# Softmax attention by pairs of heads, with unnormalised split probabilities, in place of attention by single heads with normalised ones

**Profiler page.** The page is one execution under the profiler, slowest core; times in us unless marked ns, Lnnn a source line. Parts: engine busy times, 40 slices in busy tenths (PEclk is TensorE's granted clock), DMA queues, the critical chain, the costliest instruction groups (busy, mean ns, idle before and its releaser), DMA issues. The chain is left out here.

```text
span 2713.3 us, 64830 instructions
## 1 busy us (share of the span) xinstructions
PE 2014.6 (74%) x15627; PEld 1449.0 (53%) x15627; DVE 2233.4 (82%) x8251; ACT 1681.9 (62%) x4616; POOL 1735.2 (64%) x2408
## 2 busy tenths in 40 slices
PE   2329997584328998038868999999999999995887
PEld 2319886363318888016654555555555555553565
DVE  5427999686435999579999999999999999996897
ACT  3215553453215554246548899999999999894564
POOL 5765777003774777335537888888888788884555
PEclk9999998796559999569989999999999999998999
DMA  5134443402133443520005655555555555563000
GB/s 180 53 83 123 129 132 98 136 0 109 53 81 113 128 128 115 169 70 0 0 1 106 133 136 133 134 137 135 134 132 136 132 132 136 133 135 71 16 20 27
DMA packets 703425, 272.50 MB, mean 100 GB/s; under 512 B 560020, under 2 KB 688852, under 8 KB 702468
## 3 DMA queue, kind: packets, MB, share of 16 engines
q1 hardware_dynamic: 680628, 229.75, 34.3%
q0 software_dynamic: 17408, 35.82, 4.1%
q10 hardware_dynamic: 5200, 4.84, 0.6%
HBM read 59.31 MB, written 44.24 MB: 38 GB/s over the span
## 5 line engine op out<-in xcount | busy, mean ns | idle before, releaser
L2169 ACT ACTIVATE p_prob<-p_neg,p_neg_max 128x256 f32<-128x256 f32 x1024 | 508.4, 501 | 4.0 <-DVE p_neg_max L2062 3.6
L1032 POOL DMA_INDIRECT results_by_token<-p_e_result,p_e_slot x288 | 284.0, 986 | 156.7 <-DVE p_e_result L975 80.2
L2062 DVE CUSTOM_DVE_ANT_0 p_neg<-p_s_ps,top_bias 128x256 f32<-128x256 f32 x1024 | 381.1, 407 | 0.0
L718 POOL DMA_INDIRECT rows_by_expert<-p_r_z,p_r_target x256 | 247.6, 967 | 125.0 <-issue 104.7
L2073 DVE SCALAR_TENSOR_TENSOR p_parts<-p_prob,p_scaled_inverse,p_parts 128x256 f16<-128x256 f32 x512 | 313.8, 652 | 0.0
L2261 POOL TENSOR_TENSOR p_parts<-p_prob,p_parts 128x512 f16<-128x512 f32 x256 | 296.8, 1160 | 0.0
L2291 PE MATMUL p_o_ps<-p_probT,p_val 128*128 128x256 f16 x1024 | 281.8, 275 | 15.0 <-DMA p_probT<-p_parts 9.8
L869 PE MATMUL p_e_o_ps<-p_w,p_e_hT 128*128 x2304 | 281.4, 275 | 0.7 <-ACT p_e_hT L906 0.6
L2293 PE MATMUL p_o_ps<-p_probT,p_val 128*128 128x256 f16 x1024 | 279.1, 273 | 0.0
L2292 PE MATMUL p_o_ps<-p_probT,p_val 128*128 128x256 f16 x1024 | 279.1, 273 | 0.0
L2254 POOL TENSOR_SCALAR p_prob<-p_prob,p_inverse 128x256 f32<-128x256 f32 x512 | 273.2, 546 | 0.4 <-DVE p_inverse L2068 0.2
(11 more groups left out here) (280 smaller groups left out, 5714.8 us busy)
## 6 DMA issues: line engine op xcount, KB each, us to landing
p_e_z<-rows_by_expert SPq DMA_DIRECT2D x144, 129.0 KB
p_e_affine<-p_affine SPq DMA_DIRECT2D x144, 128.0 KB, 2.0
p_got<-results_by_token SPq DMA_DIRECT2D x64, 256.0 KB, 3.0
p_e_b<-p_b SPq DMA_DIRECT2D x144, 64.0 KB
p_probT<-p_parts SPq DMA_TRANSPOSE x512, 2.8
results_by_token<-p_e_result,p_e_slot POOLq DMA_INDIRECT x288
p_r_w<-in_w SPq DMA_DIRECT2D x2, 2048.0 KB, 10.4
p_w<-in_w SPq DMA_DIRECT2D x2, 2048.0 KB, 12.4
```

What stands on the lines that cost most here:

```text
L718: pool.indirect_dma_start(dram_rows, bass.IndirectOffsetOnAxis(ap=target[s][:, r, k:k + 1], axis=0), z[s][:, r, k, :], None).then_inc(scat ...
L1032: pool.indirect_dma_start(dram_results, bass.IndirectOffsetOnAxis(ap=slot[q][:, t:t + 1], axis=0), result[q % 2][:, t, :], None).then_inc( ...
L2062: ins = v.tensor_tensor_reduce(neg[k % NEGS][:, t, :], s_ps[k % SCORES][:, t, :], bias[:, t, h, :], -1.0 / SCORE_SCALE, HUGE, ALU.add, ALU ...
L2169: ins = act.activation(prob[k % PROBS][:, t, :], neg[k % NEGS][:, t, :], ACT.Exp, bias=neg_max[k % NEGS][:, t:t + 1], scale=-1.0, accum_ou ...
```

**Timings so far.**

- time, median of 3 runs: 2719.27 us (2716.34 to 2721.87)
- profiled execution, time / span: 2714.91 us / 2713.3 us
- PE busy, share of the span: 2014.6 us, 74%
- DVE (VectorE): 2233.4 us, 82%
- ACT (ScalarE): 1681.9 us, 62%
- POOL (GpSimd): 1735.2 us, 64%
- mean granted TensorE clock: 0.917

**Computes.**

```python
q = shape(hidden_states @ w_q)
k = shape(hidden_states @ w_k)
v = shape(hidden_states @ w_v)
scores = jnp.einsum('bhqd,bhkd->bhqk', q, k)
position_bias = compute_bias(rel_bias_table, S, S)
scores = scores + position_bias
attn = jax.nn.softmax(scores.astype(jnp.float32), axis=-1).astype(scores.dtype)
ctx = jnp.einsum('bhqk,bhkd->bhqd', attn, v)
ctx = jnp.transpose(ctx, (0, 2, 1, 3)).reshape(B, S, INNER)
return ctx @ w_o
```

**Change tried.** The work now runs by pairs: a pair is two heads of one sequence, 16 in a group and 256 in the phase. The exponentials are raised by the logarithm of the probability scale and split without being normalised. The high part is made by ScalarE for even pairs and by GpSimd for odd ones, and GpSimd makes every low part. High and low part are transposed by one DMA each. The output weights are no longer folded into the values: the values are 64 wide, the two heads of a pair go to the two column halves of TensorE, and the inverse of the row sums, split into fp16 parts by two small VectorE steps, is spread over the same partitions by eight more matmuls with an identity. ScalarE copies the spread inverse out of PSUM, VectorE multiplies the output by it, and once per sequence TensorE multiplies the collected outputs of all heads by the output weights in fp32. Projections alternate between queries with keys (both banks) and values (both banks), three such steps to four pairs; the values are projected from a copy of the transposed input that a DMA makes. The buffers are 4 pairs of probabilities, 2 pairs of scores and 2 banks of outputs, and outputs follow four pairs behind. The added side of the diff, cut to its core (what it replaces stands in the section on the kernel before):

```diff
+            def raise_max(i, p):
+                v.wait_ge(max_done, nth(i, p))
+                v.scalar_tensor_tensor(raised[p % NEGS][:], neg_max[p % NEGS][:], 1.0, raises[:], ALU.mult, ALU.add).then_inc(max_ready, 1)
+            def invert(i, p):
+                v.wait_ge(exp_ready, nth(i, p))
+                v.reciprocal(inverse[p % PROBS][:], total[p % PROBS][:]).then_inc(inverted, 1)
+            def keep_inverse_high(i, p):
+                v.wait_ge(inverted, nth(i, p))
+                v.scalar_tensor_tensor(inverse_parts[p % PROBS][:, HIGH], inverse[p % PROBS][:].rearrange("p h t -> p t h"), INVERSE_SCALE,
+                                       ones[:], ALU.mult, ALU.mult).then_inc(inverse_high, 1)
+            def keep_inverse_low(i, p):
+                v.wait_ge(inverse_high, nth(i, p))
+                v.scalar_tensor_tensor(inverse_parts[p % PROBS][:, LOW], inverse[p % PROBS][:].rearrange("p h t -> p t h"), INVERSE_SCALE,
+                                       inverse_parts[p % PROBS][:, HIGH], ALU.mult, ALU.subtract).then_inc(inverse_ready, 1)
+            def normalise_output(i, p):
+                g, b, n = place(p)
+                v.wait_ge(wide_kept, nth(i, p))
+                if (g, b, n) == (0, 1, 0) and not first_group(i):
+                    v.wait_ge(r_done[1], i)
+                v.sem_inc(max_begun, 1)
+                v.tensor_tensor(outT[b][:, g * QUAD_PAIRS + n, :], o_ps[p % OUTPUTS][:, 0, :], inverse_wide[p % OUTPUTS][:], ALU.mult)\
+                    .then_inc(o_kept, 1)
...
+            def keep_low_qk(i, g, n):
+                for of, bank in ((Q, first_ps), (K, second_ps)):
+                    v.wait_ge(qk_high[of], qk_use(i, g, n))
+                    v.scalar_tensor_tensor(qkT[g % 2][:, LOW, of, n, :], bank[:], QK_RESCALE, qkT[g % 2][:, HIGH, of, n, :], ALU.mult, ALU.subtract)\
+                        .then_inc(qk_low[of], 1)
...
+            def add_result(i, b):
+                v.wait_ge(r_done[b], i + 1)
+                xs = x_res[:, bass.ds(i * GT + b * SEQ_TILES, SEQ_TILES), :]
+                bank = (first_ps, second_ps)[b]
+                v.scalar_tensor_tensor(xs, bank[:, 0:SEQ_TILES * D].rearrange("p (t d) -> p t d", d=D), RESULT_RESCALE, xs, ALU.mult, ALU.add)\
+                    .then_inc(r_added[b], 1)
...
             def body(i, first, ahead):
+                for p in range(GROUP_PAIRS):
+                    g, j = p // QUAD, p % QUAD
+                    before = {n: pair_before(i, p, n) for n in (1, 2, 5)}
+                    if before[5]:
+                        normalise_output(*before[5])
+                    if before[2]:
+                        keep_inverse_high(*before[2])
+                    if p + 1 < GROUP_PAIRS or ahead:
+                        biased_max(*pair_behind(i, p, 1))
+                    if before[2]:
+                        keep_inverse_low(*before[2])
+                    if p + 1 < GROUP_PAIRS or ahead:
+                        raise_max(*pair_behind(i, p, 1))
+                    if p == RESULT_PAIRS[0] + 1 and not first:
+                        add_result(i - 1, 0)
+                    if p == RESULT_PAIRS[1] + 1 and not first:
+                        add_result(i - 1, 1)
+                    if p == RESULT_PAIRS[1] + 2 and not first:
+                    if p == Z_PAIR + 1 and ahead:
                         keep_low_z(i + 1)
...
+            def exponent(i, p):
+                act.wait_ge(max_ready, nth(i, p))
+                if not early(i, p, PROBS):
+                    act.wait_ge(p_low, nth(i, p) - PROBS)
+                    act.wait_ge(inverse_ready, nth(i, p) - PROBS)
+                for h in range(2):
+                    for t in range(SEQ_TILES):
+                        ins = act.activation(prob[p % PROBS][:, h, t, :], neg[p % NEGS][:, h, t, :], ACT.Exp, bias=raised[p % NEGS][:, h, t:t + 1],
+                                             scale=-1.0, accum_out=total[p % PROBS][:, h, t:t + 1])
                 ins.then_inc(exp_ready, 1)
...
+            def high_part(i, p):
+                act.wait_ge(exp_ready, nth(i, p))
+                if not early(i, p, PROBS):
+                    act.wait_ge(turned[p % TURNS], 32 * (turn_use(i, p) - 1))
+                act.activation(parts[p % PROBS][:, HIGH], prob[p % PROBS][:], ACT.Copy).then_inc(p_high[BY_ACT], 1)
+            def keep_wide(i, p):
+                act.wait_ge(o_done, nth(i, p))
+                act.activation(inverse_wide[p % OUTPUTS][:], o_ps[p % OUTPUTS][:, 1, :], ACT.Copy).then_inc(wide_kept, 1)
...
+            def take_high_qk(i, g, n):
+                for of, bank in ((Q, first_ps), (K, second_ps)):
+                    act.wait_ge(qk_done[of], qk_use(i, g, n))
+                    act.activation(qkT[g % 2][:, HIGH, of, n, :], bank[:], ACT.Copy, scale=QK_RESCALE).then_inc(qk_high[of], 1)
...
             def body(i, first, ahead):
+                for p in range(GROUP_PAIRS):
+                    if p == Z_PAIR + 1 and ahead:
+                        take_high_z(i + 1)
+                    slot = slot_before(i, p, first, ahead)
+                    if slot:
+                        target, j = follows(slot[0], slot[1] // QUAD), slot[1] % QUAD
+                        if j < QUAD_PAIRS:
+                            take_high_qk(*target, j)
+                        else:
+                            take_high_v(*target)
+                    exponent(i, p)
+                    if p == Z_PAIR - 3 and ahead:
                         normalise(i + 1)
+                    if owner(p) == BY_ACT:
+                        high_part(i, p)
+                    before = pair_before(i, p, OUTPUT_LAG)
+                    if before:
+                        keep_wide(*before)
             act.preload_act_table_set("exp_and_others")
+            act.activation(ident_half[:], ident[:], ACT.Copy).then_inc(ident_ready, 1)
...
+            def high_part(i, p):
+                pool.wait_ge(exp_ready, nth(i, p))
+                if not early(i, p, PROBS):
+                    pool.wait_ge(turned[p % TURNS], 32 * (turn_use(i, p) - 1))
                 pool.sem_inc(taken, 1)
+                pool.tensor_scalar(parts[p % PROBS][:, HIGH].rearrange("p h t n -> p (h t n)"), prob[p % PROBS][:].rearrange("p h t n -> p (h t n)"),
+                                   ones[:, 0, 0:1], 1.0, ALU.mult, ALU.mult).then_inc(p_high[BY_POOL], 1)
+            def low_part(i, p):
+                pool.wait_ge(p_high[owner(p)], nth_high(i, p))
+                pool.tensor_tensor(parts[p % PROBS][:, LOW].rearrange("p h t n -> p (h t n)"), prob[p % PROBS][:].rearrange("p h t n -> p (h t n)"),
+                                   parts[p % PROBS][:, HIGH].rearrange("p h t n -> p (h t n)"), ALU.subtract).then_inc(p_low, 1)
+            def group(i):
+                for p in range(GROUP_PAIRS):
+                    if owner(p) == BY_POOL:
+                        high_part(i, p)
+                    low_part(i, p)
...
+            def project_qk(i, g, n):
+                if n > 0:
+                    pe.wait_ge(qk_low[Q], qk_use(i, g, n) - 1)
+                    pe.wait_ge(qk_low[K], qk_use(i, g, n) - 1)
+                elif g > 0 or not first_group(i):
+                    for b in range(GROUP_SEQS):
+                        pe.wait_ge(v_low[b], v_use(i, g) - 1)
+                if (g, n) == (0, 0):
+                    pe.wait_ge(z_low, i + 1)
+                for of, bank in ((Q, first_ps), (K, second_ps)):
+                    pair = g * QUAD_PAIRS + n
+                    three_passes(bank[:], [part[:, of, pair, :] for part in (w_high, w_low)], [zT[:, part, :] for part in (HIGH, LOW)])\
+                        .then_inc(qk_done[of], 1)
+            def project_v(i, g, src, z_behind):
+                for of in (Q, K):
+                    pe.wait_ge(qk_low[of], qk_use(i, g, QUAD_PAIRS - 1))
+                if not first_group(i):
+                    if g == 1:
+                        pe.wait_ge(r_added[0], i)
+                    if g == 2:
+                        pe.wait_ge(r_added[1], i)
+                if z_behind:
+                    pe.wait_ge(z_low, i + 2)
+                for b, bank in ((1, second_ps), (0, first_ps)):
+                    for t in range(SEQ_TILES):
+                        toks = slice((b * SEQ_TILES + t) * P, (b * SEQ_TILES + t + 1) * P)
+                        ins = three_passes(bank[:, t * QUAD * D_HEAD:(t + 1) * QUAD * D_HEAD], [src[:, part, toks] for part in (HIGH, LOW)],
+                                           [part[:, V, g * QUAD_PAIRS:(g + 1) * QUAD_PAIRS, :].rearrange("p n c -> p (n c)") for part in (w_high, w_low)])
+                    ins.then_inc(v_done[b], 1)
...
+                            ins = pe.matmul(s_ps[p % SCORES * 2 + h][:, t, :], qkT[g % 2][half, q_part, Q, n, rows],
+                                            qkT[g % 2][half, k_part, K, n, toks], start=c == 0, stop=c + 1 == len(PASSES))
```

(158 more changed lines are left out.)

456 lines of the change are left out of this document (146 added, 310 removed).

**Effect.** The edit cost 13.6% of the run time.

| | before | after |
|---|---|---|
| time, median (lowest to highest) | 2721.76 us (2716.34 to 2725.6), 8 runs | 3093.95 us (3084.09 to 3106.57), 8 runs |
| ratio to before, 95% interval | | 1.1364 [1.134, 1.1388] |
| span of the profiled execution | 2713.3 us | 3090.7 us |
| mean granted TensorE clock | 0.917 | 0.864 |

What follows compares the result with a forecast made beforehand. A ring of waits, not ScalarE's 3.6 us, was taken to bound the attention: 3.7 us a pair, 4.0 with group work, 4.05 to 4.1 with semaphore hops, so about 1050 us and 2730 in all, 8 in 10 between 2640 and 2810.

Steps and rivals of the forecast that it cites:

- The price of the small steps: VectorE, per pair in the attention: three new small steps estimated at 0.1 us each, within a fall from 4.0 to about 3.1 us.
- the ring of waits: Attention: VectorE's product, maxima and copies, TensorE's projection, ScalarE's taking wait on each other: about 4.2 us, 3.7 us a pair.
- GpSimd off the path: Attention: GpSimd's subtraction of twice the size and every second high part take about 3.2 us a pair, under ScalarE's 3.6.
- TensorE at full clock: In the attention before the change, TensorE was read as busy 237.7 of 260 us at full clock; projection some 0.9 us.
- The results that hold up other work: Once a group of 16 pairs: two results delaying the value projections, with layer normalisation, statistics and z chain, estimated 5 us.
- The time: Whole kernel: 2730 us, attention about 1050 for 1040, 4.05 to 4.1 us a pair; chances 0.38 faster, 0.53 slower.

**Why the prediction was wrong.**

The main cause of the 372 us is that VectorE's three small steps which read two tensors in SBUF are held until GpSimd's running instruction ends. The high part of the inverse took 1.00 us on average for 0.15 us of work, the raising of the maximum 0.31, the low part 0.26, in each of 256 pairs. Cutting GpSimd's instructions into four, with VectorE's program unchanged, gave back 197 us, and this tells the cause from a mere shortening of VectorE's program. Without the three steps on VectorE the kernel took 2797.0 us, 297 us less. Up to 74 us of these can be the steps' own cost: running free they cost VectorE 0.07, 0.11 and 0.11 us from start to start, 0.29 us a pair (an estimate from the changed kernel's timeline).

- **The price of the small steps.** This is the step of the prediction that failed. VectorE was forecast to fall from 4.0 to 3.1 us a pair, with the three new small steps estimated at 0.1 us each, and the ring of waits was added up without them. For steps that run free 0.1 us was right; held, the three took 1.57 us together, and VectorE was busy 4.2 us a pair (199.38 of 260 us, at 5.49 us a pair). The only step of that size in the rows read for the forecast was the reciprocal, but it reads one tensor, and at 0.166 us it is never held. The trace of the kernel before had the sign in it. Its low part of 256 elements, from two tensors in SBUF, took 0.65 us on average, nearly as long as a copy of 512 elements with one of its tensors in PSUM (0.68 us). By instruction (least, median, greatest in ns):

```profile
L2073 DVE SCALAR_TENSOR_TENSOR p_parts<-p_prob,p_scaled_inverse,p_parts x314: 470/693/773, 1742.1 to 2377.3; 128x256 f16<-128x256 f32 x157
```

  The 50 of these that began with GpSimd idle took 0.47 to 0.48 us. The 264 that began under an instruction of GpSimd took 0.55 to 0.77 us, and 254 of them ended 0.27 us after its end. So the holding was there already, only short, because GpSimd's instructions beside it were short (0.48 us for most).
- **GpSimd off the path.** Its 3.2 us a pair was read as slack. By count that was right (it was busy 48% of the attention, 2.7 us a pair), but the change nearly doubled the length of its subtraction, from 1.16 to 2.13 us, and the length is what a held VectorE step pays. Moreover, in every second pair the start of the subtraction and that of VectorE's step hang on the same engine: ScalarE ends the high part, then copies the spread inverse. So the small step meets a fresh subtraction again and again, and its median was 1.23 us.
- **The ring of waits.** It was forecast that VectorE's output product, four maxima and two copies, then a projection on TensorE, then ScalarE's taking of it close a ring of 4.2 us. With the small steps off VectorE it was 4.2 us, so these terms were right. In the changed kernel the same chain took 7.2 us, because two held steps (1.47 and 0.97 us) stand in it ahead of the copies, and because the waiting TensorE then worked at a lower clock. Running free, the three steps would still add about 0.3 us to it (the estimate above).
- **TensorE at full clock.** The mean granted clock was 1.00 before, 0.86 in the changed attention and 0.97 without the small steps on VectorE. After 3.74 us of idling a pass of 512 columns took 0.63 us instead of 0.38, at the lower of the two levels (1.2 GHz). From the end of the copies to ScalarE's taking it was 1.6 us instead of 1.0, so 0.6 of the ring's 3.0 us came this way. The clock followed the waits; what it costs in the whole was not taken apart.
- **The results that hold up other work.** They were put into a sum of 5 us a group. The wait for the collected output's buffer alone was 5 us a group; a second buffer took 33 us off the changed kernel, 53 and 57 us once one or two of the small steps were off VectorE, and nothing once all three were.
- **The time.** 2730 us was forecast and 3094 measured. That both lie above the kernel before was luck: the forecast had about 10 us for the ring and no term for the holding. With the three steps off VectorE 2797 us remain, 80 us above the kernel before on the same chip (2716.8 us), with 4.32 us a pair (723 exponentials in 780 us). In that version ScalarE makes two small steps more, 0.19 us a pair from start to start. If all of that lies on ScalarE's path, it is 49 us, an estimate, and 4.13 us a pair would be left, near the forecast of 4.05 to 4.1 us. This was not tried, and that version also spares VectorE the steps' own 0.3 us, so it is not shown that the sum would have held without the holding.

The remaining 80 us were not taken apart further; 7 us of them lie ahead of the first exponential.

**What to carry to other kernels.**

In these runs a VectorE instruction kept to the time of its size under a working GpSimd only if at most one of its tensors lay in SBUF; with two, 0.15 us became 1.0 on average. The holding showed as busy time, so look at the least and the greatest duration of a line, not only at its mean. Taking one held step away can hand the wait to the next step of that kind: taking the first, the second and the third off VectorE gave back 160, then 15, then 121 us. Shorter GpSimd instructions helped all of them at once (197 us). Moving work to an engine with free time is not free if its instructions become longer. And a wait in the trace need not be on the path: the wait for the buffer stood there to the end, and a second buffer then gave back nothing.

**What the runs showed of the hardware.**

- Four values in each partition, read from two SBUF tensors, took VectorE between 0.145 and 2.081 us; where the step was held, its end fell within 0.03 us of the end of GpSimd's instruction. With one of the tensors in PSUM, or with one tensor only, nothing was held.
- The holding goes both ways. In the changed kernel GpSimd's subtractions were not lengthened (2.121 to 2.148 us for all 174). In the kernel before, 127 of GpSimd's 314 normalisations of 256 elements for the odd units began while a low part ran on VectorE and took 0.64 us, ending 0.34 to 0.35 us after it; the other 187 took 0.47 to 0.49 us.
- Two products of 64 columns in the two halves of TensorE run side by side: the 12 output matmuls of a pair took 0.85 us together, like the 12 score matmuls with 64 rows each (0.83 us). They begin in twos, 3 to 4 ns apart, and a new two about every 109 ns; in the kernel before one output matmul of full width began every 109 ns.
- Cut into four, GpSimd's subtraction went from 2.129 to 2.68 us in all (4 x 0.669), its copy from 1.122 to 1.91 us (4 x 0.477).
